# Language-model tower on 8 cores: three groups of rows turned by VectorE and two transfers through HBM instead of by TensorE, and a front in another order

## The chip, the cores and the metric

The program runs on the 8 cores of one Trainium2 chip. The 32 sequences are shared out four to a core; the cores exchange nothing, and every core holds all weights. The metric is the device time of one execution in microseconds (us), which is that of the slowest core.

## The reference, cut to what matters

Each token id picks a row of 256 numbers out of a table, times a keep factor (`h`). Two residual blocks follow:

```
h  = weight[ids] * keep[ids]                       # 32 x 512 x 256
n1 = layernorm(h)
u  = conv4(n1 @ in_w[:512].T) + conv_b             # causal, 4 taps, per channel; res = n1 @ in_w[512:].T
g  = u * sigmoid(softplus(u @ dt_w.T + dt_b))
y[t] = 0.9 * y[t-1] + 0.1 * g[t]
h  = h + y @ out_w.T + res
n2 = layernorm(h)
xd = blocks of 32 of n2, scaled by their maximum / 7.5 and rounded to a 6-bit float grid, scaled back
h  = h + xd @ q(ffn_w).T + ffn_b                   # ffn_w quantised in the same way
```

All of it is fp32. The kernel gets there with TensorE's one-pass format by splitting an operand into a high part and the remainder (`_hi`, `_lo`) and adding three products: hi*hi, hi*lo, lo*hi.

## The kernel before, in words

A core works through its sequences 0 to 3, each of 512 tokens (4 chunks of 128). There is no planner: the program gives each engine its own list of calls, in an order written out by hand near the end of each engine's block, and semaphores tie the lists together. An engine takes its list strictly in order, so a call that waits holds up all that stand behind it.

For one sequence s the chain is: POOL gathers the rows by an indirect DMA (`gather`, L325); ACT applies the keep factor (`mask_rows`, L522); layernorm gives `n1`, tokens on partitions. The projections need channels on partitions, so TensorE turns `n1` in 8 blocks of 128x128 into PSUM (`transpose_n1`, L1132, into `psU`). ACT copies that into `nT_hi` (`split_nT`, L561), DVE subtracts to give `nT_lo` (L842). TensorE makes u (`in_proj`, L1207 to L1214), four tiles m of 128 channels; ACT does the first tap (`first_tap`, L568), DVE the other three of each tile (`convolve`, L853), ACT `u_hi` (`split_u`, L575), POOL `u_lo` (L373). TensorE makes the gate's argument (`dt_proj`, for the last sequence in halves, `last_dt_proj`), ACT its tanh (`tanh`, L580; `last_tanh`, L593), DVE the product g (`gate`, L862; `last_gate`, L870), ACT and POOL split it (`split_g`). TensorE applies `out_w` (`out_proj`, `last_out_proj`), DVE runs the recurrence (`scan`, L882), TensorE brings it back to tokens and adds the residual part (`merge`, in `psO`), DVE adds h (`add_h`, L891) and takes statistics.

For the second block ACT makes `n2` (`normalise2`, L606), DVE does `block_max` (L928), `block_scale` (L934), `inverse_scale`, `round_to_grid` (L947, into `q8`) and `dequantise` (L955, into `xd`). TensorE turns `xd` of sequences 0 and 1 in 8 blocks into `psU` (`transpose_all_xd`, L1151); ACT and DVE split it into `xT_hi` (L612) and `xT_lo` (L961); TensorE multiplies (`linear`, L1386 to L1388); DVE adds the result (`add_linear`, L968). POOL adds the bias (`add_bias`, L411). The last two sequences take another way (`transpose_xd`, `last_linear`), which the change leaves alone.

The sequences overlap: while TensorE is in the projections of s, the second block of s-2 or s-1 runs on the other engines. Each of the psU tiles is freed by the readers of what was turned into it. SP issues the loads at the start and the stores at the end of each sequence, and waits in between. The weights' `_lo` parts are made while the kernel runs: `in_lo` on DVE, `dt_lo` (four calls `dt_proj_lo(k)`, L337) on POOL.

Of the kernel before, what the change touches and what calls it, by code (L numbers as in the profile page):

```python
# [1556 lines left out]
```

## Time and profile before

| | us |
|---|---|
| median of 3 runs (154.47 to 155.48) | 154.54 |
| the profiled execution | 155.78 |
| its span on the slowest core, core 1 | 154.0 |
| span of the other seven cores | 151.5 to 152.0 |
| TensorE busy on core 1 | 136.7 (89%) |
| VectorE busy | 116.7 (76%) |
| ScalarE, GpSimd busy | 84.1, 90.9 |

The profiled execution took 1.78 us more than its span, and 1.24 us more than the median. All rows are of core 1 unless they say otherwise. Times count from the span's start. PE is TensorE, DVE VectorE, ACT ScalarE, POOL GpSimd, SP the engine that only issues transfers.

### The profile page before, as it was taken

To read this page: it belongs to the slowest core of one execution; us is meant where nothing else is said; L and a number is where in the kernel's file an instruction comes from. 1 tells how busy PE (TensorE), PEld (TensorE's weight loads), DVE (VectorE), ACT (ScalarE), POOL (GpSimd) and SP (SyncE) were. 2 spreads that over 40 slices of the span, in tenths; PEclk is the share of its full clock that TensorE was granted. 3 is DMA by queue.
4 is the path that set the end of the run, shared out by engine and by line. 5 is a ranking of instruction groups with operands and counts; after the bars stand their busy time and mean duration, and the time that the engine had idled before them with its cause. 6 is when DMAs were issued, how large, how long until landed. Compare 5 with 4: busy or idle time off the path is not lost.

```text
span 154.0 us, 2217 instructions; the slowest of 8 cores (151.5 to 154.0 us)
## 1 busy us (share of the span) xinstructions
PE 136.7 (89%) x788; PEld 118.9 (77%) x788; DVE 116.7 (76%) x202; ACT 84.1 (55%) x162; POOL 90.9 (59%) x104
## 2 busy tenths in 40 slices
PE   0095996979899999999999989999999999999990
PEld 0083995857688789878789778987999989999770
DVE  0155339999799998999999945799999444997950
ACT  3254368659699765559881448653423297005530
POOL 5752798898899880838993623629626266040260
PEclk9999999999999999999999999999999999999999
DMA  4765136600310011000000000000300000030016
GB/s 47 237 135 187 47 103 196 111 6 7 95 36 2 0 37 35 0 0 0 0 4 0 0 0 0 0 4 0 136 0 0 4 0 2 4 136 0 2 44 228
DMA packets 5035, 7.12 MB, mean 46 GB/s; under 512 B 800, under 2 KB 3744, under 8 KB 5024
## 3 DMA queue, kind: packets, MB, share of 16 engines
q1 hardware_dynamic: 4112, 4.86, 10.3%
q0 software_dynamic: 768, 2.11, 6.0%
q8 instruction: 6, 0.10, 0.3%
q14 instruction: 5, 0.04, 0.1%
q10 hardware_dynamic: 144, 0.01, 0.1%
HBM read 4.88 MB, written 2.10 MB: 45 GB/s over the span
## 4 chain that ended last, share of the span: by engine, by line
PE 59%; DVE 24%; DMA 5%; ACT 3%; issue 3%; POOL 3%; DVEq 0%; ACTq 0%
DVE u L853 10%; DMA rows<-table,ids 4%; PE psT L1301 2%; PE psT L1300 2%; PE psT L1304 2%; PE psU L1207 2%; PE psU L1214 2%; PE psU L1208 2%; POOL rows L325 2%; PE psO L1320 2%; PE psO L1321 2%; PE psO L1322 2%; PE psO L1416 2%; PE psT L1230 2%; PE psZ L1229 2%
## 5 line engine op out<-in xcount | busy, mean ns | idle before, releaser
L853 DVE SCALAR_TENSOR_TENSOR u<-psU,smalls,u 128x511 f32<-128x511 f32 (+2 forms) x36 | 25.8, 744 | 3.3 <-ACT u L568 2.8
L373 POOL TENSOR_TENSOR u_lo<-u,u_hi 128x512 fp32r<-128x512 f32 x16 | 21.7, 1366 | 7.6 <-ACT u_hi L575 7.0
L379 POOL TENSOR_TENSOR g_lo<-g,g_hi 128x512 fp32r<-128x512 f32 x12 | 15.8, 1336 | 12.4 <-ACT g_hi L586 12.4
L325 POOL DMA_INDIRECT rows<-table,ids x16 | 17.4, 1087 | 5.1 <-issue 3.2
L575 ACT ACTIVATE u_hi<-u 128x512 fp32r<-128x512 f32 x16 | 10.0, 632 | 12.5 <-DVE u L853 12.2
L568 ACT ACTIVATE u<-psU,smalls 128x512 f32<-128x512 f32 x12 | 9.3, 780 | 7.7 <-PE psU L1214 6.4
L1104 PE MATMUL psZ<-ident 128*128 128x128 f32 x20 | 4.8, 428 | 7.6 <-DMA rows<-table,ids 7.6
L1229 PE MATMUL psZ<-u_hi,dt_hi 128*128 128x512 f32 x24 | 9.8, 407 | 1.2 <-ACT u_hi L575 1.2
L1104 PEld LDWEIGHTS psZ<-ident 128*128 128x128 f32 x20 | 4.5, 331 | 7.6 <-issue 7.6
L522 ACT ACTIVATE rows<-rows 128x256 f32<-128x256 f32 x16 | 7.8, 505 | 3.9 <-DMA rows<-table,ids 3.9
L1229 PE MATMUL psT<-u_hi,dt_hi 128*128 128x512 f32 x24 | 9.7, 403 | 0.0
L1320 PE MATMUL psO<-in_hi,nT_hi 128*128 128x256 f32 x32 | 9.6, 300 | 0.0
L1300 PE MATMUL psT<-g_hi,ow_hi 128*128 128x512 f32 x24 | 9.6, 400 | 0.0
L1301 PE MATMUL psT<-g_hi,ow_lo 128*128 128x512 f32 x24 | 9.5, 396 | 0.0
L1304 PE MATMUL psT<-g_lo,ow_hi 128*128 128x512 f32 x24 | 9.5, 396 | 0.0
L1230 PE MATMUL psT<-u_hi,dt_lo 128*128 128x512 f32 x24 | 9.5, 396 | 0.0
L1230 PE MATMUL psZ<-u_hi,dt_lo 128*128 128x512 f32 x24 | 9.5, 396 | 0.0
L538 ACT ACTIVATE n<-rows,nmr,rstd 128x256 f32<-128x256 f32 x14 | 7.5, 595 | 3.1 <-POOL nmr L366 2.3
L1321 PE MATMUL psO<-in_lo,nT_hi 128*128 128x256 f32 x32 | 9.0, 282 | 0.0
L1322 PE MATMUL psO<-in_hi,nT_lo 128*128 128x256 f32 x32 | 9.0, 281 | 0.0
L853 DVE SCALAR_TENSOR_TENSOR u<-psO,smalls,u 128x511 f32<-128x511 f32 (+2 forms) x12 | 8.7, 742 | 0.2
L403 POOL TENSOR_TENSOR rstd<-ve,neg_half 128x2 f32<-128x2 f32 x2 | 2.3, 1149 | 11.0 <-DVE ve L923 11.0
(206 smaller groups left out, 451.0 us busy)
## 6 DMA issues: line engine op xcount, KB each, us to landing
dt_stage<-dt_wT SPq DMA_DIRECT2D x4, 256.0 KB, 3.2
out<-h SPq DMA_DIRECT2D x2, 512.0 KB, 2.9
g<-in_wT SPq DMA_DIRECT2D x2, 384.0 KB, 5.2
ow_stage<-out_wT SPq DMA_DIRECT2D x1, 512.0 KB, 4.4
out<-h SPq DMA_DIRECT2D x2, 256.0 KB, 2.3
rows<-table,ids POOLq DMA_INDIRECT x16, 3.2
h<-ffn_w SPq DMA_DIRECT2D x1, 256.0 KB, 4.7
out<-dt_stage SPq DMA_DIRECT2D x1, 256.0 KB, 2.5
```

Source lines behind the costliest of these rows:

```text
L325: pool.indirect_dma_start(out=rows[:, s, c, :], out_offset=None, in_=table, in_offset=at).then_inc(done, 16)
L373: pool.tensor_tensor(u_lo[:, m, :], u[:, m, :], f32(u_hi[:, m, :]), ALU.subtract).then_inc(u_lo_ready[m], 1)
L379: pool.tensor_tensor(g_lo[:, m, :], g[:, m, :], f32(g_hi[:, m, :]), ALU.subtract).then_inc(g_lo_ready[m], 1)
L853: dve.scalar_tensor_tensor(u[:, m, back:T], u_psum_tile(s, m)[:, 0:T - back], conv_w[:, m, TAPS - 1 - back:TAPS - back], u[:, m, back:T], ...
L1229: pe.matmul(z_psum_tile(m), dt_hi[:, k, o], u_hi[:, k, :], start=(k == 0), stop=False)
L1230: pe.matmul(z_psum_tile(m), dt_lo[:, k, o], u_hi[:, k, :], start=False, stop=False)
L1300: pe.matmul(psT[:, d, :], ow_hi[:, k, o], g_hi[:, k, :], start=(k == 0), stop=False)
L1301: pe.matmul(psT[:, d, :], ow_lo[:, k, o], g_hi[:, k, :], start=False, stop=False)
L1304: ins = pe.matmul(psT[:, d, :], ow_hi[:, k, o], g_lo[:, k, :], start=False, stop=(k == M - 1))
L1320: pe.matmul(psO[:, c, :], nT_hi[:, s % 2, k, t], in_hi[:, k, RES], start=(start and k == 0), stop=False)
L1321: pe.matmul(psO[:, c, :], nT_hi[:, s % 2, k, t], in_lo[:, k, RES], start=False, stop=False)
L1322: ins = pe.matmul(psO[:, c, :], nT_lo[:, s % 2, k, t], in_hi[:, k, RES], start=False, stop=(stop and k == KD - 1))
```

## The change

Part one: the turning of `n1` of sequence 3 and of `xd` of sequences 0 and 1. TensorE's three groups of 8 transposes are gone. ACT now writes `n1` of sequence 3 and `n2` of sequences 0 and 1 with the columns in another order; DVE turns all 32x32 blocks of [128, 1024] with one instruction each (`turn_n1`, `turn_blocks`); the result is written to a buffer in HBM (from SP for `n1`, from ACT's queue for `xd`) and read back by four transfers from SP, one per 32 partitions, in 1 KB pieces, which puts the blocks where they belong. `split_nT(3)` and `split_xT` then read SBUF instead of PSUM.

```diff
+        x_blocks, n_blocks, nT = (t[:].rearrange("p a b -> p (a b)") for t in (linear_copy, xT_2, xT_3))
+        xT = sb("xT", [P, C * D])
+        turned_n = nc.dram_tensor("turned_n", (P, C * D), F32, kind="Internal").ap()
+        turned_x = nc.dram_tensor("turned_x", (P, C * D), F32, kind="Internal").ap()
...
+            def load_blocks(to, turned, loaded):
+                for q in range(QUARTERS):
+                    blocks = turned.rearrange("(a j) (q n) -> q j a n", a=QUARTERS, q=QUARTERS)[q]
+                    sp.dma_start(to[q * BLOCK:(q + 1) * BLOCK, :].rearrange("j (a n) -> j a n", a=QUARTERS),
+                                 blocks).then_inc(loaded, 16)
+            def reorder_n():
+                sp.wait_ge(n_turned, 1)
+                sp.dma_start(turned_n, n_blocks).then_inc(n_written, 16)
+                sp.wait_ge(n_written, 16)
+                load_blocks(nT, turned_n, nT_loaded)
+            def reorder_x(s):
+                sp.wait_ge(x_written, 16 * (s + 1))
+                if s > 0:
+                    sp.wait_ge(xT_lo_ready, s)
+                load_blocks(xT, turned_x, xT_loaded)
...
+            reorder_n()
+            reorder_x(0)
             sp.wait_ge(result_ready, 1)
             store(0)
+            reorder_x(1)
...
+            def write_turned(s):
+                act.wait_ge(x_turned, s + 1)
+                act.dma_start(turned_x, x_blocks).then_inc(x_written, 16)
             def split_xT(s):
-                act.wait_ge(xd_turned, s + 1)
-                act.activation(xT_hi[:], psU[:], ACT.Copy).then_inc(xT_hi_ready, 1)
+                act.wait_ge(xT_loaded, QUARTERS * 16 * (s + 1))
+                act.activation(by_token(xT_hi[:]), xT_by_token, ACT.Copy).then_inc(xT_hi_ready, 1)
...
+            def turn_n1():
+                dve.wait_ge(n1_ready, NSEQ)
+                dve.transpose(n_blocks, flat(n1[:])).then_inc(n_turned, 1)
+            def turn_blocks(s):
+                dve.wait_ge(xd_ready, s + 1)
+                if s > 0:
+                    dve.wait_ge(x_written, 16 * s)
+                dve.transpose(x_blocks, flat(xd[:])).then_inc(x_turned, 1)
             def split_xT(s):
                 dve.wait_ge(xT_hi_ready, s + 1)
-                dve.tensor_tensor(xT_lo[:], psU[:], f32(xT_hi[:]), ALU.subtract).then_inc(xT_lo_ready, 1)
+                dve.tensor_tensor(by_token(xT_lo[:]), xT_by_token, f32(by_token(xT_hi[:])),
+                                  ALU.subtract).then_inc(xT_lo_ready, 1)
...
-            transpose_n1(3)
             dt_proj(2, (2, 3), (0, 1))
-            transpose_all_xd(0)
             for m in range(M):
                 dt_proj(2, (m,), (2, 3))
-            linear(0)
 
             in_proj_hi(3, 0)
             in_proj_hi(3, 1)
             in_proj_lo(3, 0)
             in_proj_lo(3, 1)
             out_proj(2)
+            linear(0)
...
             merge(2, 0)
             merge(2, 1)
-            transpose_all_xd(1)
```

With it go changes of order. On DVE, `turn_n1` stands after `dequantise(0)`, `turn_blocks(0)` after the convolution of sequence 2; `split_nT(3)` after `gate(2, 0)`, `split_xT(0)` after `gate(2, 3)`, the block work of sequence 1 behind `convolve(3, 0 and 1)`, and `dequantise(1)` and `turn_blocks(1)` behind `convolve(3, 2 and 3)`. On POOL:

```diff
             split_g(2, 3)
-            add_bias(1)
             split_u(3, 0)
             split_u(3, 1)
+            add_bias(1)
             split_u(3, 2)
```

Part two, the front: `dt_lo` of k = 0 and 1 is made on DVE, between `first_split_nT(1)` and the first convolution; on POOL the gathers of sequences 2 and 3 stand together behind the `u_lo` of the sequence before; ACT's `mask_rows` of 2 and 3 move back accordingly (that of 3 now ahead of `first_tap(2, 0)`); TensorE's first products are reordered without adding or removing one, so that `in_lo` is needed later.

```diff
             gather(1, range(0, C))
-            dt_proj_lo(0)
-            dt_proj_lo(1)
-            gather(2, range(0, 1))
             split_u(0, 0)
-            gather(2, range(1, 2))
+            dt_proj_lo(2)
             split_u(0, 1)
-            dt_proj_lo(2)
+            split_u(0, 2)
             moments1()
             inverse_root1(1)
-            split_u(0, 2)
             dt_proj_lo(3)
             split_u(0, 3)
-            gather(2, range(2, C))
-            gather(3, range(0, 2))
+            gather(2, range(0, C))
```

Three places in the order. First POOL, from the `g_lo` of sequence 2 to the statistics behind the `u_lo` of sequence 3 (`h<-h,bias` is `add_bias(1)`, `x4` four calls in a row); before:

```order
L379 TENSOR_TENSOR g_lo<-g,g_hi 128x512 x4
L411 TENSOR_TENSOR h<-h,bias 128x1024
L373 TENSOR_TENSOR u_lo<-u,u_hi 128x512 x4
L392 TENSOR_TENSOR nm<-mv,minus 128x4
L393 TENSOR_TENSOR ve<-mv,eps 128x4
```

And now:

```order
L424 TENSOR_TENSOR g_lo<-g,g_hi 128x512 x4
L418 TENSOR_TENSOR u_lo<-u,u_hi 128x512 x2
L456 TENSOR_TENSOR h<-h,bias 128x1024
L418 TENSOR_TENSOR u_lo<-u,u_hi 128x512 x2
L437 TENSOR_TENSOR nm<-mv,minus 128x4
```

`add_bias(1)` has moved behind two of the four `u_lo`.

Second DVE, from the end of `convolve(3, 0 and 1)` (before) and from `round_to_grid(1)` (now) to `add_h(2, 0)`, with `scanned` the recurrence of sequence 2 and `h<-h,psO` `add_linear(0)`; before:

```order
L955 SCALAR_TENSOR_TENSOR xd<-q,bscale 128x1024
L968 TENSOR_TENSOR h<-h,psO 128x1024
L882 SCALAR_TENSOR_TENSOR scanned<-decay,psT 128x512 x2
L853 SCALAR_TENSOR_TENSOR u<-psU,smalls,u 128x511
L853 SCALAR_TENSOR_TENSOR u<-psU,smalls,u 128x510
L853 SCALAR_TENSOR_TENSOR u<-psU,smalls,u 128x511
L853 SCALAR_TENSOR_TENSOR u<-psU,smalls,u 128x509
L853 SCALAR_TENSOR_TENSOR u<-psU,smalls,u 128x510
L853 SCALAR_TENSOR_TENSOR u<-psU,smalls,u 128x509
L891 TENSOR_TENSOR h<-rows,psO 128x512
```

And now:

```order
L1021 SCALAR_TENSOR_TENSOR q<-n,brecip 128x1024
L956 SCALAR_TENSOR_TENSOR scanned<-decay,psT 128x512 x2
L1051 TENSOR_TENSOR h<-h,psO 128x1024
L927 SCALAR_TENSOR_TENSOR u<-psU,smalls,u 128x511
L927 SCALAR_TENSOR_TENSOR u<-psU,smalls,u 128x510
L927 SCALAR_TENSOR_TENSOR u<-psU,smalls,u 128x511
L927 SCALAR_TENSOR_TENSOR u<-psU,smalls,u 128x509
L927 SCALAR_TENSOR_TENSOR u<-psU,smalls,u 128x510
L927 SCALAR_TENSOR_TENSOR u<-psU,smalls,u 128x509
L1031 SCALAR_TENSOR_TENSOR xd<-q,bscale 128x1024
L1039 STREAM_TRANSPOSE linear_copy<-xd 128x1024
L965 TENSOR_TENSOR h<-rows,psO 128x512
```

The rounding has come behind the first half of the convolution, dequantising behind the second, and the turn (`STREAM_TRANSPOSE`) is new between it and `add_h`.

Third ACT, from the last `u_hi` of sequence 3 to its last `g_hi` (`psZ<-psZ` and `psT<-psT` are `last_tanh`, `xT_hi` is `split_xT(1)`); before:

```order
L575 ACTIVATE u_hi<-u 128x512 x2
L612 ACTIVATE xT_hi<-psU 128x1024
L593 ACTIVATE psZ<-psZ,gate_b 128x256 x2
L593 ACTIVATE psT<-psT,gate_b 128x256 x2
L599 ACTIVATE g_hi<-g 128x2x256
L593 ACTIVATE psZ<-psZ,gate_b 128x256 x2
L599 ACTIVATE g_hi<-g 128x2x256
L593 ACTIVATE psT<-psT,gate_b 128x256 x2
L599 ACTIVATE g_hi<-g 128x2x256 x2
```

And now:

```order
L626 ACTIVATE u_hi<-u 128x512 x2
L667 DMA turned_x<-linear_copy 128x1024
L644 ACTIVATE psZ<-psZ,gate_b 128x256 x2
L644 ACTIVATE psT<-psT,gate_b 128x256 x2
L650 ACTIVATE g_hi<-g 128x2x256
L644 ACTIVATE psZ<-psZ,gate_b 128x256 x2
L650 ACTIVATE g_hi<-g 128x2x256
L671 ACTIVATE xT_hi<-xT 128x1024
L644 ACTIVATE psT<-psT,gate_b 128x256 x2
L650 ACTIVATE g_hi<-g 128x2x256 x2
```

`xT_hi` has gone from ahead of the four tanh to ahead of the last of them, and the write to HBM stands where it was.

## Rows read from the trace of the kernel before

**Rows 1.** Page: busy time of each engine, then the chain's shares by engine.

```profile
PE 136.7 (89%) x788; PEld 118.9 (77%) x788; DVE 116.7 (76%) x202; ACT 84.1 (55%) x162; POOL 90.9 (59%) x104
...
PE 59%; DVE 24%; DMA 5%; ACT 3%; issue 3%; POOL 3%; DVEq 0%; ACTq 0%
```

**Rows 2.** Timeline of PE: start, duration, line, out<-in, count, [idle before <-releaser].

```profile
39.25 0.47 PE L1207 MATMUL psU<-nT_hi,in_hi 128*128 128x512 f32 x1 [0.70 <-DVE nT_lo L842]
...
84.68 1.06 PE L1132 MATMUL psU<-ident,n 128*128 128x128 f32 x8
...
89.00 1.07 PE L1151 MATMUL psU<-ident,xd 128*128 128x128 f32 x8 [0.46 <-DVE nT_lo L842]
...
95.52 0.28 PE L1386 MATMUL psO<-ffn_hi,xT_hi 128*128 128x256 f32 x1
...
98.39 0.39 PE L1207 MATMUL psU<-nT_hi,in_hi 128*128 128x512 f32 x1
...
129.17 0.28 PE L1386 MATMUL psZ<-ffn_hi,xT_hi 128*128 128x256 f32 x1
```

**Rows 3.** Chain of waits: start, share of the path, what.

```profile
116.38 0.87 PE psU L1151 x8
```

**Rows 4.** Timeline of DVE, front and sequence 0's weights.

```profile
22.04 4.54 DVE L853 SCALAR_TENSOR_TENSOR u<-psU,smalls,u 128x511 f32<-128x511 f32 x6 [2.37 <-ACT u L568]
...
63.21 0.68 DVE L800 TENSOR_TENSOR xT<-xT,linear_copy 128x512 f32<-128x512 f32 x1
63.93 1.82 DVE L802 TENSOR_TENSOR h<-h,xT 128x512 f32<-128x512 f32 x1
```

**Rows 5.** Timeline of POOL.

```profile
63.91 2.99 POOL L379 TENSOR_TENSOR g_lo<-g,g_hi 128x512 fp32r<-128x512 f32 x2
...
104.22 2.39 POOL L411 TENSOR_TENSOR h<-h,bias 128x1024 f32<-128x1024 f32 x1
```

**Rows 6.** Page, costliest groups: count, then busy, mean ns of one, idle before.

```profile
L373 POOL TENSOR_TENSOR u_lo<-u,u_hi 128x512 fp32r<-128x512 f32 x16 | 21.7, 1366 | 7.6 <-ACT u_hi L575 7.0
```

**Rows 7.** Timeline of ACT, sequence 3.

```profile
115.28 0.63 ACT L575 ACTIVATE u_hi<-u 128x512 fp32r<-128x512 f32 x1 [0.80 <-DVE u L853]
117.29 1.03 ACT L612 ACTIVATE xT_hi<-psU 128x1024 fp32r<-128x1024 f32 x1 [1.38 <-PE psU L1151]
...
125.84 0.81 ACT L593 ACTIVATE psT<-psT,gate_b 128x256 f32<-128x256 f32 x2
```

**Rows 8.** Timeline of DVE, sequence 3 and the block work of sequence 1.

```profile
97.02 1.22 DVE L928 TENSOR_REDUCE amax<-n 128x32 f32<-128x1024 f32 x1 [1.31 <-ACT n L606]
...
99.21 0.95 DVE L934 TENSOR_SCALAR bscale<-amax 128x32 f32<-128x32 f32 x1
...
100.58 1.22 DVE L947 SCALAR_TENSOR_TENSOR q<-n,brecip 128x1024 fp8e4<-128x1024 f32 x1
101.74 4.28 DVE L853 SCALAR_TENSOR_TENSOR u<-psU,smalls,u 128x511 f32<-128x511 f32 x6
105.94 1.76 DVE L955 SCALAR_TENSOR_TENSOR xd<-q,bscale 128x1024 f32<-128x1024 fp8e4 x1
107.62 1.21 DVE L968 TENSOR_TENSOR h<-h,psO 128x1024 f32<-128x1024 f32 x1
108.75 2.32 DVE L882 TENSOR_TENSOR_SCAN scanned<-decay,psT 128x512 f32<-128x512 f32 x2
...
115.17 0.68 DVE L891 TENSOR_TENSOR h<-rows,psO 128x512 f32<-128x512 f32 x1
...
118.35 1.22 DVE L961 TENSOR_TENSOR xT_lo<-psU,xT_hi 128x1024 fp32r<-128x1024 f32 x1
...
122.42 0.69 DVE L870 SCALAR_TENSOR_TENSOR g<-psZ,u 128x512 f32<-128x512 f32 x1 [2.14 <-ACT psZ L593]
```

**Rows 9.** Page, DMA issues: queue, count, KB each, us from issue to landing.

```profile
out<-h SPq DMA_DIRECT2D x2, 512.0 KB, 2.9
...
ow_stage<-out_wT SPq DMA_DIRECT2D x1, 512.0 KB, 4.4
```

More of the change, by code:

```diff
@@ L456, in _ @@
             split_u(1, 3)
-            gather(3, range(2, C))
+            gather(3, range(0, C))
             inverse_root2(0)
@@ L557, in split_nT @@
             def split_nT(s):
+                if s == LAST:
+                    act.wait_ge(nT_loaded, QUARTERS * 16)
+                    act.wait_ge(merged[1], s - 1)
+                    act.activation(by_token(nT_hi[:, s % 2]), nT_by_token, ACT.Copy).then_inc(nT_hi_ready, 1)
+                    return
                 act.wait_ge(n1_turned, s)
@@ L657, in _ @@
             split_nT(1)
-            mask_rows(2, range(0, 2))
             tanh(0, 0)
@@ L665, in _ @@
             tanh(0, 3)
+            mask_rows(2, range(0, 2))
             split_g(0, 2)
@@ L680, in _ @@
             tanh(1, 1)
-            mask_rows(3, range(0, 2))
             split_g(1, 0)
@@ L685, in _ @@
             tanh(1, 2)
+            mask_rows(3, range(0, 2))
+            tanh(1, 3)
             mask_rows(3, range(2, C))
-            tanh(1, 3)
             first_tap(2, 0)
@@ L708, in _ @@
             tanh(2, 2)
-            normalise2(1)
-            split_g(2, 1)
-            split_g(2, 2)
-            tanh(2, 3)
-            first_tap(3, 0)
-            first_tap(3, 1)
-            split_g(2, 3)
+            split_g(2, 1)
+            tanh(2, 3)
+            split_xT(0)
+            split_g(2, 2)
+            first_tap(3, 0)
+            split_g(2, 3)
+            first_tap(3, 1)
+            normalise2(1)
             split_u(3, 0)
@@ L722, in _ @@
             split_u(3, 3)
-            split_xT(1)
+            write_turned(1)
             last_tanh(0, 0)
@@ L728, in _ @@
             last_split_g(0, 1)
+            split_xT(1)
             last_tanh(1, 1)
@@ L1028, in _ @@
             dequantise(0)
+            turn_n1()
             convolve(2, 2, 2, 3, 2, 3, 3)
+            turn_blocks(0)
             add_h(1, 0)
@@ L1034, in _ @@
             variance2(1)
+            gate(2, 0)
             split_nT(3)
-            split_xT(0)
-            gate(2, 0)
             gate(2, 1)
             gate(2, 2)
+            gate(2, 3)
+            split_xT(0)
+            convolve(3, 0, 0, 1, 0, 1, 1)
             block_max(1)
-            gate(2, 3)
             block_scale(1)
@@ L1044, in _ @@
             round_to_grid(1)
-            convolve(3, 0, 0, 1, 0, 1, 1)
-            dequantise(1)
-            add_linear(0)
             scan(2, 0)
             scan(2, 1)
+            add_linear(0)
             convolve(3, 2, 2, 3, 2, 3, 3)
+            dequantise(1)
+            turn_blocks(1)
             add_h(2, 0)
@@ L1056, in _ @@
             variance2(2)
+            split_bias()
+            last_gate(0, 0)
+            last_gate(0, 1)
+            last_gate(1, 0)
+            last_gate(1, 1)
             split_xT(1)
-            split_bias()
-            for half in range(2):
-                last_gate(half, 0)
-                last_gate(half, 1)
             scan(LAST, 0, 0)
```

94 lines of the change are left out of this document (62 added, 32 removed).

## The prediction, made before the changed kernel had run

> **What bounds the kernel now.** I read the page's busy times and its chain first, then the timeline of PE for its gaps, then the timelines of the engines that PE waits for. PE is busy 89% of the span and carries 59% of the chain; DVE carries 24% at 76% busy [rows 1]. From the start of the second sequence's projection (39.25) to the end of the last halves PE runs nearly without a gap: the two waits that matter here are 0.70 us at 39.25 and 0.46 us at 89.00, both for DVE's `nT_lo`, which frees psU [rows 2]. The reader is to see that PE sets the pace but that DVE is close behind: ahead of the first `last_gate` it is idle 2.14 us, waiting for ACT's tanh [rows 8], so DVE may be delayed by about that much against PE before it becomes the bound.
>
> The second thing to see is a conflict between DVE and POOL. L800 and L802 are the same instruction (two SBUF inputs, 128x512), yet take 0.68 and 1.82 us [rows 4]; the second begins just after POOL's `g_lo` has begun [rows 5], a pair of which takes 2.99 us; one alone is about 1.3 (the like, `u_lo`, has a mean of 1.37 with such waits in it [rows 6]). So an instruction of this kind waits until POOL's running one has ended, and POOL's next one waits for it in turn. The same is seen where `dequantise(1)` (1.76 us) meets `add_bias(1)`, begun at 104.22 and 2.39 long: it ends about 1.1 after POOL's end [rows 5, 8]. `block_scale(1)`, on 32 columns, takes 0.95 us behind a `g_lo` [rows 8]. Instructions that read PSUM, such as `convolve`, show none of it.
>
> **What is taken off PE.** Each group of 8 transposes is worth 0.87 us on the chain [rows 3]; the other two last the same 1.06 to 1.07 on the timeline [rows 2]. Three of them are 2.61, and the wait of 0.46 at 89.00 goes with its cause: 3.07 us. `linear(0)` (95.52 to 98.39, 2.87 us [rows 2]) is moved, not saved.
>
> **The front.** The two `dt_lo` on DVE (0.68 each, by L800) fit into its idle 2.37 us ahead of the first convolution [rows 4], so they cost nothing; without that cover it would be 1.4. POOL is two such instructions freer early on, and `u_lo(0, 2)` comes sooner. The most that can come of it is the 0.70 of PE's wait [rows 2]; below, a loss of some tenths is possible, since ACT's `mask_rows(3)` now stands ahead of `first_tap(2, 0)`, on which DVE's long run of convolution and block work starts. I take a gain of 0.2, with 0 to 0.7 as ends.
>
> **The turn of n1.** `turn_n1` stands ahead of `convolve(2, 2 and 3)`, 4.2 us of work by the like of 101.74 to 105.94 [rows 8], which ended about where PE turned `n1` (84.68). A turn is in no row; the nearest are DVE's one-input reduction of 128x1024, 1.22 us, and `q` of the same size, 1.22 [rows 8]. I take 1.2, with 0.6 (nothing excludes two columns a step) and 2.5 (held by a POOL instruction of 1.3 first) as ends. So it ends near 81.7. A trip is a write of 512 KB, for which the stores stand at 2.9 us, and four reads, together 512 KB in 1 KB pieces like the load of `ow_stage`, 4.4 us in one transfer [rows 9]; four on one queue may overlap to less. I take 2.9 + 0.1 + 4.0 = 7.0, ends 5.8 and 8.9. `nT_hi` can start near 88.7 and take 1.0 [rows 7]. PE wants it at `in_proj(3)`, now 98.39 - 2 x 0.87 - 0.46 - 2.87 - 0.2 = 93.1. The cover is about 3 us. Behind it in ACT's queue stands `tanh(2, 0)`, which is wanted about then too. I cost this trip at nothing. `xd(0)` likewise: `linear(0)` now stands behind `out_proj(2)`.
>
> By the Trainium skill (VectorE: DVE Perf Modes, Rules for kernel authors) a 128x128 transpose belongs on TensorE where PSUM will do as its destination. By the rows a group costs PE 0.87 and DVE 1.2 plus a trip of 7.0, which speaks for the rule on price; but the price falls on PE in one case and beside it in the other. By the rule the sum keeps only the front, 154.3; by the rows it goes on as follows. The Vector Engine (DVE) Microarchitecture Reference of the Trainium skill (3.8, the reshape front-end) lets a turn run at one element per cycle and lane: at 0.96 GHz an estimate of 1.07 us for 1024, which would make the sum 0.1 less a turn.
>
> **DVE from the third sequence on** decides. In step with PE, ACT's queue holds `tanh(2, 3)`, `split_xT(0)`, `split_g(2, 2)` and `first_tap(3, 0)`: 0.6 + 1.0 + 0.6 + 0.6 by the rows of their sizes [rows 7], from 93.2 to 96.0; up to 0.9 more, because `nT_lo` now stands between the first two gates. I take 96.6 for the start of `convolve(3, 0 and 1)` (before: 101.74). From there, DVE does:
> - the convolution, 4.2 (101.74 to 105.94), to 100.8; `amax` 1.2, to 102.0 [rows 8].
> - `block_scale(1)`. `u_hi(3, 1)` takes 0.63 [rows 7] behind the convolution, so POOL has begun `u_lo(3, 1)` at about 101.6; at 1.37 by its mean [rows 6] it ends at 103.0, and holds `block_scale` until then. POOL's next instruction is now `add_bias(1)`, 2.39 us, to 105.4; `round_to_grid`, two SBUF inputs, is held by it and ends 1.1 later, at 106.5. Before, `q` took its 1.22 at once, as POOL had nothing to do [rows 8].
> - both scans 2.3, `add_linear(0)` 1.1, the convolution 4.2: 114.1.
> - `dequantise(1)` behind `u_lo(3, 2)`, 1.7: 115.8. `turn_blocks(1)`, 1.2: 117.0.
> - `add_h(2)` and its statistics 3.2 (115.17 to 118.35 [rows 8]), the bias 0.8 (what is left of the time to the idle 2.14 after `xT_lo`): 121.0, the first `last_gate`. Before: 122.42. So of PE's 3.27 DVE passes on 1.4.
>
> **The turn of xd(1)** takes the rest. Turned at 117.0, the trip of 7.0 ends at 124.0. ACT holds `split_xT(1)` there, with the last `last_tanh` queued behind: 1.0 + 0.8 [rows 7], then DVE's `last_gate` 0.7 [rows 8], at 126.5, then `xT_lo`. It reads SBUF now, where before it read PSUM; if it gets ahead of POOL's next `g_lo`, it ends 1.2 later, 127.7; if not, 1.3 more, 129.0. The two become ready within 0.1 us of each other, so I take the middle: `linear(1)` starts between 127.8 and 129.1, where before it started at 129.17 [rows 2]. The rest of the program is as before and follows it. The end comes 0.1 to 1.4 us sooner, 0.7 in the middle.
>
> **The sum.** -3.07 (PE) - 0.2 (front) + 1.9 (DVE's new run up to the first `last_gate`) + 0.7 (trip and `xT_lo`, net) = -0.7. Against the profiled execution that is 155.78 - 0.7 = 155.1; it was 1.24 above the median, so the median comes to 154.54 - 0.7 = 153.8. Its own range: 153.0 to 154.8.
>
> **The rivals.**
> - *PE stays the bound.* `add_bias(1)` does not hold `round_to_grid`, because POOL or DVE is some tenths elsewhere; that saves 1.9 to 2.8 us of DVE. Then the gates meet the tanh and `linear(1)` starts at 129.17 - 3.27 = 125.9, or 1.3 later behind `g_lo`: -3.2 to -1.9, 152.0 in the middle. For it: the busy share of PE, and that the sum of such waits is a matter of tenths. Against it: `block_scale` falls 0.4 behind the start of `u_lo(3, 1)` by any start of the convolution, as both hang on its end.
> - *The turns are held by POOL too, and the kernel gets slower.* Place: `turn_n1` behind `ffn_lo`, `turn_blocks(0)` and `turn_blocks(1)` behind a `u_lo` each, just begun. Price: 1.3 at the last, on both the gates and the trip, and about 1.0 of the first two at `first_tap(3, 0)`: 2.3 on top of the forecast, +1.6, or 156.1. It decides from the point where the last turn ends 0.7 later than 117.0. For it: one-input instructions can be held too (`bscale`). Against it: the reduction of 1024 columns is also one, and its row shows no such wait [rows 8]. The rule of the Trainium skill above, that such transposes go to TensorE, would come true in this way.
> - *The trip is slow:* no row shows a read of what was just written. At 8.9 `xT(1)` is 1.9 later and all behind it: +1.2, 155.7.
>
> **Chances.** Forecast 0.44, PE stays the bound 0.28, turns held 0.20, slow trip 0.08. A measurement of this kernel tells a difference of about 1% (1.55 us) from none. Faster by over 1% (below 153.0): the first rival and the low edge of the forecast, 0.33. Slower by over 1% (above 156.1): half of the turns held, and two troubles together, 0.18. Within: 0.49. The range goes from 151.6, inside the first rival, to 156.6, above the second's middle; some 0.1 lies out on either side.
>
> **What would show it.** In the changed profile: PE without transposes between 80 and 120; `STREAM_TRANSPOSE` at 1.2; from the end of `convolve(3, 1)` to the end of `q` 5.7 us, with `add_bias` beneath; the first `last_gate` 1.4 earlier and PE waiting for it in `last_out_proj(0)`; the trip at 7.0; ACT idle ahead of `split_xT(1)`; a PE wait for `xT_lo` at `linear(1)`. Wrong would make it above all a `q` of 1.2, a turn of over 2, or a trip of other than 6 to 8 us.

## The result, and the profile of the changed kernel

The change is slower: 156.73 us, median of four runs (156.31 to 161.48), against 154.52 for the kernel before; ratio 1.0139, 95% interval 1.0105 to 1.0173. (One run, 161.48, was disturbed on one die; ratios here leave such runs out, and every run more than 1.5% above the fastest of its kernel, so that where a kernel scatters its ratio flatters it against the median, which is of all runs.) The forecast was 153.8, with a range to 156.6. The profiled run took 156.67, on core 0, with a span of 154.8.

The page after: busy times, the clock that TensorE was granted in 40 slices, the chain's shares.

```profile
PE 135.5 (87%) x764; PEld 116.9 (75%) x764; DVE 123.7 (80%) x207; ACT 83.3 (54%) x162; POOL 88.3 (57%) x102
...
PEclk9999999999999999999999999999999985799998
...
PE 42%; DVE 31%; DMA 10%; issue 8%; ACT 3%; POOL 3%; SPq 1%; DVEq 0%; ACTq 0%
```

PE lost 17 points of the chain [rows 1]; DVE, DMA and "issue" took them. The 24 transposes are gone, yet PE is busy only 1.2 us less: what it does takes longer where PEclk shows 8, 5, 7. The timeline of PE on core 0, the slowest of this run (columns as in [rows 2]), has the gaps:

```profile
34.77 0.47 PE L1288 MATMUL psU<-nT_hi,in_hi 128*128 128x512 f32 x1 [0.32 <-DVE nT_lo L916]
...
93.34 0.50 PE L1383 MATMUL psT<-g_hi,ow_hi 128*128 128x512 f32 x1 [0.23 <-ACT g_hi L637]
95.21 0.50 PE L1387 MATMUL psT<-g_lo,ow_hi 128*128 128x512 f32 x1 [1.14 <-POOL g_lo L424]
120.79 0.38 PE L1370 MATMUL psU<-g_lo,ow_hi 128*128 128x256 f32 x1 [0.65 <-POOL g_lo L430]
122.02 0.39 PE L1370 MATMUL psU<-g_lo,ow_hi 128*128 128x256 f32 x1 [0.27 <-POOL g_lo L430]
127.40 0.55 PE L1469 MATMUL psZ<-ffn_hi,xT_hi 128*128 128x256 f32 x1 [3.23 <-issue]
127.75 0.42 PE L1470 MATMUL psZ<-ffn_lo,xT_hi 128*128 128x256 f32 x1
127.97 0.41 PE L1471 MATMUL psZ<-ffn_hi,xT_lo 128*128 128x256 f32 x1
```

The waits from 93 on add up to 5.5 us (0.4 of it was there before), about what PE had gained: 3.07 for the groups, and 2.4 at `in_proj(1)` (34.77, where core 0 of before began at 37.16). The new one of 3.23 stands ahead of `linear(1)`; before, PE went into it without a wait [rows 2]. The profile names no releaser for it ("issue"); by the program, `linear(1)` waits for `xT_lo(1)`, which ends 0.1 us ahead of it (below). The same place on core 1 of the same run:

```profile
125.54 0.36 PE L1469 MATMUL psZ<-ffn_hi,xT_hi 128*128 128x256 f32 x1 [2.85 <-issue]
125.73 0.28 PE L1470 MATMUL psZ<-ffn_lo,xT_hi 128*128 128x256 f32 x1
125.85 0.28 PE L1471 MATMUL psZ<-ffn_hi,xT_lo 128*128 128x256 f32 x1
```

Here two products start 0.12 us apart, on core 0 it is 0.22. The windows of both cores show why (us, busy time and instructions of PE, PEld, DVE, ACT and POOL, then PEclk, DMA share, GB/s; core 0 first):

```profile
125.00:130.00 5.00, 2.60 (x12) 2.63 (x13) 4.93 (x7) 2.60 (x5) 3.44 (x2) 0.64 0.00 0
130.00:135.00 5.00, 5.00 (x32) 5.00 (x32) 2.63 (x3) 0.00 (x0) 0.00 (x0) 0.68 0.00 0
135.00:140.00 5.00, 5.00 (x41) 4.72 (x40) 4.35 (x10) 0.97 (x2) 1.80 (x2) 1.00 0.30 108
...
125.00:130.00 5.00, 4.46 (x38) 4.49 (x38) 4.90 (x8) 0.82 (x2) 1.58 (x1) 1.00 0.00 0
130.00:135.00 5.00, 5.00 (x43) 4.87 (x42) 4.90 (x11) 0.35 (x1) 1.79 (x2) 1.00 0.31 108
```

On core 0 the granted clock, 1.00 until then, falls behind the idle time, from the level of 2.4 GHz to that of 1.2, and is back at 1.00 from 135 on; on core 1 it holds. Such a drop of the granted clock is called a fall from here on. By core, "tail" being the time from the start of `linear(1)` to the end of the span:

| core | before: `in_proj(1)` | `linear(1)` | tail | after: `in_proj(1)` | wait | `linear(1)` | mean clock 125-130, 130-135 | tail |
|---|---|---|---|---|---|---|---|---|
| 0 | 37.16 | 127.07 | 24.8 | 34.77 | 3.23 | 127.40 | 0.64, 0.68 | 27.4 |
| 1 | 39.25 | 129.17 | 24.8 | 34.24 | 2.85 | 125.54 | 1.00, 1.00 | 24.9 |
| 2 | 36.40 | 126.30 | 25.2 | 35.28 | 2.78 | 126.09 | 0.73, 0.93 | 26.5 |
| 3 | 36.86 | 126.76 | 24.9 | 33.83 | 2.96 | 125.11 | 0.66, 1.00 | 26.7 |
| 4 | 36.77 | 126.64 | 25.2 | 35.98 | 2.69 | 127.51 | 0.76, 0.90 | 26.6 |
| 5 | 37.19 | 126.99 | 25.0 | 34.85 | 2.87 | 125.78 | 0.66, 1.00 | 26.4 |
| 6 | 36.49 | 126.31 | 25.2 | 34.52 | 3.16 | 126.06 | 0.74, 0.91 | 26.6 |
| 7 | 36.90 | 126.76 | 25.0 | 35.18 | 2.54 | 127.11 | 0.85, 0.81 | 26.4 |

With tails of 24.9 the latest core would end at 127.51 + 24.9 = 152.4, and the run take 154.3, as before. That hides two things that cancel: `in_proj(1)` starts 0.8 to 5.0 us earlier (2.1 between the middle cores), but from there to `linear(1)` it is now 90.8 to 92.6 us, against 89.8 to 89.9 before. So up to `linear(1)` the turns cost 0.9 to 2.7 us, and the front covers it.

Why the wait is there: timeline of DVE on core 0, then of POOL, then of ACT.

```profile
81.43 1.24 DVE L1039 STREAM_TRANSPOSE linear_copy<-xd 128x1024 f32<-128x1024 f32 x1
...
93.99 4.29 DVE L927 SCALAR_TENSOR_TENSOR u<-psU,smalls,u 128x511 f32<-128x511 f32 x6
...
100.77 2.98 DVE L1021 SCALAR_TENSOR_TENSOR q<-n,brecip 128x1024 fp8e4<-128x1024 f32 x1
...
113.01 1.25 DVE L1039 STREAM_TRANSPOSE linear_copy<-xd 128x1024 f32<-128x1024 f32 x1
...
118.03 0.67 DVE L944 SCALAR_TENSOR_TENSOR g<-psZ,u 128x512 f32<-128x512 f32 x1
...
124.97 2.33 DVE L1043 TENSOR_TENSOR xT_lo<-xT,xT_hi 128x1024 fp32r<-128x1024 f32 x1
```

```profile
80.81 2.73 POOL L418 TENSOR_TENSOR u_lo<-u,u_hi 128x512 fp32r<-128x512 f32 x2 [3.48 <-ACT u_hi L626]
...
100.26 2.39 POOL L456 TENSOR_TENSOR h<-h,bias 128x1024 f32<-128x1024 f32 x1
...
124.95 3.48 POOL L430 TENSOR_TENSOR g_lo<-g,g_hi 128x512 fp32r<-128x512 f32 x2 [2.98 <-ACT g_hi L650]
```

```profile
86.04 1.06 ACT L607 ACTIVATE nT_hi<-xT 128x1024 fp32r<-128x1024 f32 x1 [3.86 <-DMA xT<-turned_n]
...
91.71 1.06 ACT L671 ACTIVATE xT_hi<-xT 128x1024 fp32r<-128x1024 f32 x1 [0.39 <-DMA xT<-turned_x]
...
122.57 1.06 ACT L671 ACTIVATE xT_hi<-xT 128x1024 fp32r<-128x1024 f32 x1 [1.96 <-DMA xT<-turned_x]
123.54 0.79 ACT L644 ACTIVATE psT<-psT,gate_b 128x256 f32<-128x256 f32 x2
```

`q` lasts 2.98 under `add_bias` (before 1.22 [rows 8]); the last turn ends at 114.3, and ACT waits for its trip until 122.57, 8.3 later; the last tanh and gate queue behind; `xT_lo` begins 0.02 after POOL's `g_lo` and takes 2.33 instead of 1.22, to 127.30. Earlier on, `split_xT(0)` (91.71) waits for its trip too, 9.0 after its turn's end at 82.67, and `convolve(3, 0)` starts 2.28 behind it; on all eight cores it starts 2.28 or 2.29 behind `split_xT(0)`, and that 0.02 after its last read has landed.

### The profile page after: what moved, and what is told of

Its sections match the earlier page's. It is cut to its first block, busy times and chain, and to the rows that moved or that the text cites. A ratio compares the mean times of both kernels' runs of the same rounds, so it can differ in the third digit from the quotient of the medians.

```text
span 154.8 us, 2186 instructions; the slowest of 8 cores (150.4 to 154.8 us)
## 1 busy us (share of the span) xinstructions
PE 135.5 (87%) x764; PEld 116.9 (75%) x764; DVE 123.7 (80%) x207; ACT 83.3 (54%) x162; POOL 88.3 (57%) x102
## 4 chain that ended last, share of the span: by engine, by line
PE 42%; DVE 31%; DMA 10%; issue 8%; ACT 3%; POOL 3%; SPq 1%; DVEq 0%; ACTq 0%
DVE u L927 12%; DMA rows<-table,ids 3%; DVE scanned L956 3%; PE psZ L1193 3%; DMA turned_x<-linear_copy 3%; DVE xd L1031 3%; PE psT L1387 2%; DMA xT<-turned_x 2%; PE psT L1383 2%; PE psT L1384 2%; PE psO L1499 2%; POOL g_lo L430 2%; DVE stats L979 1%; DMA ids<-x 1%; PE psZ L1469 1%
## 5 line engine op out<-in xcount | busy, mean ns | idle before, releaser
L424 POOL TENSOR_TENSOR g_lo<-g,g_hi 128x512 fp32r<-128x512 f32 x12 | 16.6, 1394 | 6.3 <-ACT g_hi L637 6.2
L369 POOL DMA_INDIRECT rows<-table,ids x16 | 16.3, 1018 | 5.5 <-issue 4.0
L662 ACT ACTIVATE n<-dt_stage,nmr,rstd 128x256 f32<-128x256 f32 x4 | 2.2, 593 | 13.5 <-POOL nmr L450 13.5
```

Source lines behind the costliest of these rows:

```text
L369: pool.indirect_dma_start(out=rows[:, s, c, :], out_offset=None, in_=table, in_offset=at).then_inc(done, 16)
L424: pool.tensor_tensor(g_lo[:, m, :], g[:, m, :], f32(g_hi[:, m, :]), ALU.subtract).then_inc(g_lo_ready[m], 1)
```

## The experiments

**Theories.** (A) PE's idle time ahead of `linear(1)`, 2.5 to 3.2 us, costs twice: it gives PE's gain back, and TensorE's clock falls behind it. (B) The tail is long for what DVE, POOL or the DMAs do in it. (C) The front is at fault. All ratios are to the kernel before, measured beside them on the same chip (154.3 to 154.5).

| kernel | median us | ratio, 95% interval | runs in the ratio |
|---|---|---|---|
| front_only | 153.63 | 0.9941 (0.9908 to 0.9974) | 7 of 10 |
| turns_only | 159.06 | 1.0286 (1.0229 to 1.0342) | 4 of 4 |
| fill_gap | 159.18 | 1.0251 (1.0161 to 1.0342) | 3 of 4 |
| fill_half | 157.36 | 1.0102 (1.0056 to 1.0147) | 6 of 11 |
| gap_before | 160.48 | 1.0386 (1.0342 to 1.0430) | 4 of 5 |
| lo_first | 155.86 | 1.0047 (1.0009 to 1.0085) | 6 of 10 |
| n2_first | 154.38 | 0.9921 (0.9880 to 0.9962) | 6 of 10 |
| bias_later | 154.30 | 0.9994 (0.9965 to 1.0024) | 9 of 10 |
| n2_bias | 152.84 | 0.9888 (0.9841 to 0.9935) | 3 of 4 |
| xd1_on_pe | 154.65 | 0.9988 (0.9957 to 1.0019) | 8 of 10 |
| xd1_bias | 155.13 | 0.9887 (0.9831 to 0.9943) | 2 of 10 |
| late_split | 157.88 | 1.0176 (1.0110 to 1.0242) | 3 of 4 |
| xd1_late_bias | 152.42 | 0.9878 (0.9843 to 0.9912) | 4 of 4 |
| n2_bias_late | 152.24 | 0.9867 (0.9810 to 0.9924) | 4 of 4 |
| n2_bias_n1pe | 151.95 | 0.9849 (0.9803 to 0.9895) | 7 of 8 |
| n2_bias_tanh | 161.71 | none (its two lowest of five: 155.14, 156.14) | none |

**The two halves of the change.** *front_only*: the kernel before with the hunks on `dt_lo`, the gathers, `mask_rows` and PE's first products. *turns_only*: the other hunks.

> The kernel before with the front alone (two dt_lo on VectorE, gathers behind the u_lo's, the order of PE's first products, the masks); no row is turned on VectorE. Recorded prediction: the front is worth 0.2 us, so 154.3. From the trace of the change (in_proj(1) starts 2.4 earlier than before on core 0, of which 1.5 is counted from the first product of the front): PE sets the pace up to linear(1) here, so 1.3 to 1.8 comes through: 152.7 to 153.2. If the front is what makes the change slow, it is 156 or more.

> The three turned groups with the front of before. If the wait ahead of linear(1) and the fall of TensorE's clock behind it make the loss, both are here as well: PE waits 2 to 3 us at linear(1), the granted clock is below 0.9 in the 5 us after it on most cores, and the time is 157 to 158.3 (the 1.5 of the front is missing). If the loss comes from the front or from both together, the turns alone give the gain of my sum, 153.5 to 154.5.

The front alone is a gain of 0.9 by the ratio and 0.7 by the medians, less than the 1.3 to 1.8 expected; C falls. The turns alone cost 4.4, a little more than expected, and 2.7 to 3.8 us of wait at `linear(1)` are there on seven cores, with a fall behind it on six of those (tails 26.4 to 27.6; 25.1 on the core that did not fall). The eighth, core 2, waited only 0.56 there: it had lost its time and its clock (0.79 and 0.53) at 95 to 105 instead.

**Is it the clock?** *fill_gap* and *fill_half*: dummy products in the gap.

```diff
             last_out_proj(0)
+            keep_clock(psO[:, 0, 0:P], FILL)        # 24, then 11
             linear(1)
```

> The change, with 24 products of the identity (128 columns each, some 2.8 us at the full clock, results not used) on PE between last_out_proj(0) and linear(1): nothing comes sooner, PE is only not idle. Clock theory: linear(1) starts where it did (125.1 to 127.4 by core), the granted clock stays at 1.00 behind it, the tail from there to the end is 24.9 on every core instead of up to 27.4, and the time is 154.2 (153.6 to 154.8). Rival (the tail is long for what DVE, POOL or the DMAs do in it): 156.7 as the change, tail 27.4.

> As fill_gap, with 11 of the identity products instead of 24: in fill_gap each took 0.22 us, not the 0.12 I had reckoned, so the 24 lasted 5.5 us and pushed linear(1) back by 2.3. 11 last 2.4 us and fit into the wait of 2.5 to 3.2. Clock theory: linear(1) starts as in the change (some 0.1 to 0.8 us of wait left), the granted clock stays 1.00 in the 5 us behind it and the tail from linear(1) to the end is 24.9 on every core; where no core loses time earlier, 153.5 to 154.5. Rival (the tail is long for other reasons): tails of 25.5 to 27.4 remain, 156.7.

Timeline of PE, core 3 of fill_half:

```profile
125.03 2.62 PE L1194 MATMUL psO<-ident 128*128 128x128 f32 x22
128.39 0.36 PE L1470 MATMUL psZ<-ffn_hi,xT_hi 128*128 128x256 f32 x1 [0.75 <-issue]
128.58 0.28 PE L1471 MATMUL psZ<-ffn_lo,xT_hi 128*128 128x256 f32 x1
128.70 0.28 PE L1472 MATMUL psZ<-ffn_hi,xT_lo 128*128 128x256 f32 x1
```

The first of the two overfilled the gap (5.5 us of products), so its time says nothing, but its tails do: 24.8 to 25.3 on all eight cores, and 24.8 to 25.2 in fill_half. No clock fell behind `linear(1)` in either. B falls for the change. The time itself missed my 153.5 to 154.5: the ratio came down only from 1.0139 to 1.0102, and the two intervals overlap. Other falls, further up at 95 to 105, were there (two of eight cores in the profiled run of fill_gap, four in that of fill_half, at 158.43), and `linear(1)` starts no earlier than in the change.

*gap_before* puts such a gap into the kernel before:

```diff
             last_out_proj(0)
+            pe.wait_ge(brecip_ready, 3)
             linear(1)
```

> The reverse: the kernel before, with one wait added on PE ahead of linear(1), for VectorE's reciprocal of the third sequence, which ended at 130.25 where linear(1) began at 127.07; so PE idles about 3.1 us there, and nothing else is changed. Clock theory: the granted clock falls behind the idle time on most cores, the tail from linear(1) to the end goes from 24.8 to 26.5 to 27.4, and the time to 159 to 160.5. Rival (an idle PE costs its own length only): tail 24.8 or less, time at most 157.4.

Timeline of PE on core 7, then the window 130 to 135 of core 0 and of core 7:

```profile
130.56 0.58 PE L1386 MATMUL psZ<-ffn_hi,xT_hi 128*128 128x256 f32 x1 [3.07 <-DVE brecip L940]
130.94 0.41 PE L1387 MATMUL psZ<-ffn_lo,xT_hi 128*128 128x256 f32 x1
131.15 0.41 PE L1388 MATMUL psZ<-ffn_hi,xT_lo 128*128 128x256 f32 x1
```

```profile
130.00:135.00 5.00, 5.00 (x44) 5.00 (x43) 2.34 (x4) 0.00 (x0) 0.00 (x0) 1.00 0.08 25
...
130.00:135.00 5.00, 4.44 (x21) 4.44 (x22) 1.70 (x3) 0.00 (x0) 0.00 (x0) 0.50 0.00 0
```

All eight cores waited the same 3.07; five fell (tails 26.4 to 28.4), three did not (25.1 to 25.5). The kernel lost 6.1 us by a wait of 3.1, as expected. So the second half of A is shown from both sides: the clock falls behind such a wait, and the tail grows with it. How much of the change's own loss is the clock's, and how much comes of the late `linear(1)`, the times do not part. What makes one core fall and the next not is not settled, since the wait was the same.

**What makes the wait.** *lo_first* puts `split_xT(1)` ahead of the last gate on DVE; *n2_first* also the third sequence's `normalise2` ahead of `split_xT(1)` on ACT and its `block_max` ahead of it on DVE.

```diff
             last_gate(1, 0)
+            split_xT(1)
             last_gate(1, 1)
-            split_xT(1)
```

> The change, with VectorE's xT_lo(1) ahead of the last last_gate instead of behind it, where it starts before POOL's g_lo and VectorE is idle anyhow. Both theories: xT_lo takes 1.2 instead of 2.33 and linear(1) starts 2.2 to 2.4 earlier; the wait of PE at linear(1) is 0.5 to 1.0 instead of 3. Clock theory: with so short a wait the clock holds as well and the end comes 2.3 + up to 2.5 earlier: 152.0 (151.4 to 152.8). Rival (clock has no part): 154.4.

> The change with all three groups on VectorE, xT_lo(1) ahead of the last last_gate as in lo_first, and the third sequence's normalise2 ahead of split_xT(1) on ScalarE (which waits 1.3 to 2.0 for the trip there) with its block_max in VectorE's idle time ahead of xT_lo. In lo_first linear(1) came 2.3 earlier but the tail grew from 24.9 to 26.6 with the clock at 1.00; my reading: block_max waited 1.5 for that normalise2, so VectorE set the tail. If so the tail is 24.8 to 25.5 here, linear(1) starts 0 to 0.5 later than in lo_first, and a core without an early loss spans 148.5 to 150; 154.0 to 155.0, by the cores whose clock falls in out_proj(2). Rival (PE and not VectorE sets that tail): tail 26.5, 155.9.

Timeline of DVE, core 1 of lo_first:

```profile
121.95 1.23 DVE L1043 TENSOR_TENSOR xT_lo<-xT,xT_hi 128x1024 fp32r<-128x1024 f32 x1 [2.30 <-ACT xT_hi L671]
...
126.45 1.22 DVE L1002 TENSOR_REDUCE amax<-n 128x32 f32<-128x1024 f32 x1 [1.50 <-ACT n L662]
```

`xT_lo` takes 1.23, PE waits at most 0.8 and no clock falls behind `linear(1)`. But the time, 155.86, missed the 152.0 expected and the rival's 154.4 as well: the tail is 26.4 to 26.8 at full clock, as DVE's `amax` waits for `n`. With that moved, tails are 24.8 to 25.6, and the kernel is 2.2% below the change by the ratios, 1.5% by the medians; 154.38 is as expected.

*bias_later* moves `add_bias(1)` alone; *n2_bias* does it on top of n2_first.

```diff
             split_u(3, 1)
-            add_bias(1)
             split_u(3, 2)
             split_u(3, 3)
+            add_bias(1)
```

> The change with nothing but add_bias(1) moved on GpSimd behind split_u(3,3). If the hold of round_to_grid alone makes the change slow: q 1.2, the last turn 1.8 earlier, the wait at linear(1) below 1.5 on all cores, few falls of the clock behind it, 153.0 to 154.5. If the order at the end counts as much (xT_lo(1) behind the last gate and GpSimd's g_lo, 2.33 instead of 1.2): the last turn is 1.8 earlier all the same, but PE comes to the wait earlier too, the wait stays above 2, the clock falls on several cores, and the time is 154.5 to 156.

> As n2_first, and add_bias(1) on GpSimd behind split_u(3,3) instead of behind split_u(3,1), so that round_to_grid(1) finds GpSimd idle. The prediction's reading (an instruction of VectorE with two SBUF inputs waits for GpSimd's running one): q takes 1.2 instead of 2.98, the last turn and the xd(1) trip come 1.8 earlier, no wait at linear(1), 0.5 to 1.5 us less than n2_first. Rival (q is long for another reason): q stays at 2.98, time as n2_first.

Timeline of DVE, then of POOL, core 3 of n2_bias:

```profile
98.79 1.23 DVE L1021 SCALAR_TENSOR_TENSOR q<-n,brecip 128x1024 fp8e4<-128x1024 f32 x1
```

```profile
110.38 2.41 POOL L456 TENSOR_TENSOR h<-h,bias 128x1024 f32<-128x1024 f32 x1
```

`q` is back at 1.23, so the hold was `add_bias`. In bias_later too `q` takes 1.22 or 1.23 on every core. This one call, moved two places, takes the whole loss away (0.9994, as expected): waits at `linear(1)` of 0 to 2.1 us, on three cores above the 1.5 expected, and on no core a fall behind them. n2_bias is 1.5 below n2_first by the medians, as expected, with 0.9 of wait left on every core.

*xd1_on_pe* gives the group of `xd(1)` back to PE; *xd1_bias* also moves `add_bias(1)`.

```diff
             merge(2, 1)
+            transpose_all_xd()        # 8 transposes of xd(1) into psU, split from there as before
```

> The change, with xd(1) turned on PE again as before (8 transposes, split out of PSUM), and n1 and xd(0) still through VectorE and HBM. If the way of xd(1) (turn, trip, ScalarE, xT_lo held by POOL) is what makes PE wait at linear(1): that wait is gone (below 0.5), the clock holds, PE pays 0.87 for the group; linear(1) starts at 123.4 to 125, and the time is 152 to 153.5. Rival (the loss comes from all of VectorE's added work, or from n1 and xd(0)): still above 155.

> As xd1_on_pe, with add_bias(1) moved as in n2_bias. In xd1_on_pe PE waited 1.55 for xd(1) at its transposes on core 4. If the hold of round_to_grid by add_bias is what made xd(1) late, that wait goes, and with it 1.0 to 1.5 us: 153.2 to 153.7. Rival: wait and time stay, 154.6.

In xd1_on_pe no core waits at `linear(1)`, every tail is 24.8 to 25.0. It still only equals the kernel before, and at 154.65 misses the 152 to 153.5 expected, though PE does two groups less and has the new front, worth 0.9: as the queues stand, n1 and `xd(0)` off PE together cost 0.7 (0.9988 against 0.9941) where I had them save two groups. In that 0.7 is a wait of PE for `xd(1)` at its transposes, 1.5 to 1.6 on seven cores, from the `q` that `add_bias` holds (2.96 to 2.98). In xd1_bias that wait is gone, but its ratio rests on two runs of ten; 155.13, the median of all, is the better number, and misses the 153.2 to 153.7 expected. On its slowest core PE waits 2.14 for `g_hi` in `out_proj(2)` and the clock is 0.63 and 0.69 behind it.

**The early trips.** What is left are falls of the clock between 95 and 105. PE and then ACT on core 4 of lo_first:

```profile
95.61 0.50 PE L1383 MATMUL psT<-g_hi,ow_hi 128*128 128x512 f32 x1 [2.13 <-ACT g_hi L637]
97.48 0.79 PE L1387 MATMUL psT<-g_lo,ow_hi 128*128 128x512 f32 x1 [1.13 <-POOL g_lo L424]
98.07 0.63 PE L1383 MATMUL psT<-g_hi,ow_hi 128*128 128x512 f32 x1
98.50 0.63 PE L1384 MATMUL psT<-g_hi,ow_lo 128*128 128x512 f32 x1
```

```profile
93.98 1.06 ACT L671 ACTIVATE xT_hi<-xT 128x1024 fp32r<-128x1024 f32 x1 [1.89 <-DMA xT<-turned_x]
```

ACT waits for the trip of `xd(0)` with `split_g(2, 2)` queued behind; PE, in `out_proj(2)`, waits for that, and its products go from 0.40 to 0.63 us. *late_split* moves `split_xT(0)` behind those splits on ACT, and behind the next convolution on DVE; *xd1_late_bias* and *n2_bias_late* do so on xd1_bias and n2_bias.

```diff
-            split_xT(0)
             split_g(2, 2)
             first_tap(3, 0)
             split_g(2, 3)
             first_tap(3, 1)
+            split_xT(0)
```

> The change, with split_xT(0) moved behind split_g(2,2), first_tap(3,0), split_g(2,3) and first_tap(3,1) on ScalarE, and behind convolve(3,0 and 1) on VectorE. If the wait of ScalarE for the trip of xd(0) is what makes PE wait in out_proj(2) (1 to 3.2 us on cores whose trips are long, in lo_first core 4 with the clock at 0.53 to 0.85 behind it), those waits fall below 1.2 on all cores and no clock falls between 90 and 105; PE may wait up to 1.5 for xT_lo(0) ahead of linear(0) instead. The wait at linear(1) stays, so 155.5 to 156.5. Rival: the trip of n1 is what delays the gates (nT_hi stands ahead of the first tanh on ScalarE); then the waits in out_proj(2) and the falls stay on the same share of cores, 156.7.

> As xd1_bias, with split_xT(0) moved behind the gates' splits as in late_split. There it took away the waits of PE for g_hi in out_proj(2) and the falls of the clock behind them, and paid with a later xd(1) trip, which does not exist here. If the trip of xd(0) in ScalarE's queue is what is left of the loss: no core with a clock below 0.95 between 90 and 105, spans of 148.5 to 150.5 on all cores, 151.8 to 152.8, faster than both kernels. Rival (VectorE's later xT_lo(0) costs as much): 153.5 as xd1_bias.

> As n2_bias, with split_xT(0) behind the gates' splits on ScalarE and behind convolve(3,0 and 1) on VectorE, as in late_split. If xd(0)'s trip in ScalarE's queue makes the waits in out_proj(2): they are gone (no wait for g_hi, g_lo below 0.4). VectorE's xT_lo(0), 1.2, now lies on the way to the last turn, so the wait at linear(1) goes from 0.9 to about 2 and eats most of it: 152.3 to 153.8. If it is n1's trip: waits as in n2_bias, and 1.2 worse, 153.8 to 154.5.

In all three no core waits for `g_hi` there and no clock falls between 90 and 105. On the change itself this is no gain, and 157.88 is above the 155.5 to 156.5 expected: DVE's `xT_lo(0)` is now in the way of `xd(1)`, and the wait at `linear(1)` grows to 2.1 to 4.9. On xd1_bias, which has no such wait, it is one: 152.42, as expected, against 155.13, with spans of 148.5 to 150.4 on all cores. n2_bias_late, 152.24, can't be told from n2_bias, as the intervals overlap; its wait at `linear(1)` stayed at 0.9 to 1.4, not 2 as I expected.

Which trip is it? *n2_bias_tanh* moves two tanh ahead of `split_nT(3)` on ACT, so that n1's trip holds no gate; *n2_bias_n1pe* gives n1 back to PE.

```diff
-            split_nT(3)
             tanh(2, 0)
             tanh(2, 1)
+            split_nT(3)
```

> As n2_bias, with the first two tanh of the third sequence ahead of split_nT(3) on ScalarE, which waits 2.4 to 4.4 us there for n1's trip. If that queue place delays the gates: waits in out_proj(2) below 0.5 on all cores, time 151.3 to 152.3. If xd(0)'s trip alone does it: waits as in n2_bias, 152.8.

> As n2_bias, with n1 turned on PE as before (8 transposes, split out of PSUM), xd(0) and xd(1) still through VectorE and HBM. If n1's trip on ScalarE ahead of the tanh's is what makes PE wait in out_proj(2): those waits (0.2 to 1.14 in n2_bias, with 1 to 2 us more for g_hi on a core now and then) fall below 0.3, PE pays 0.9 to 1.3 for the group, and the time is 152.3 to 153.2, with no clock falls. If it is xd(0)'s trip: waits as in n2_bias and the group on top, 153.5 to 154.5.

ACT on core 7 of n2_bias_tanh; then the write of `xd(0)` and SP's reads on core 1 of n2_bias, and the same two of n2_bias_n1pe:

```profile
87.01 1.05 ACT L607 ACTIVATE nT_hi<-xT 128x1024 fp32r<-128x1024 f32 x1
...
94.07 1.06 ACT L671 ACTIVATE xT_hi<-xT 128x1024 fp32r<-128x1024 f32 x1 [2.93 <-DMA xT<-turned_x]
```

```profile
83.82 0.33 ACTq L667 DMA_DIRECT2D turned_x<-linear_copy  x1
...
81.17 1.75 SPq L312 DMA_DIRECT2D xT<-turned_n  x4
88.06 1.72 SPq L312 DMA_DIRECT2D xT<-turned_x  x4
```

```profile
80.99 0.33 ACTq L655 DMA_DIRECT2D turned_x<-linear_copy  x1
...
83.75 1.76 SPq L312 DMA_DIRECT2D xT<-turned_x  x4
```

With the tanh's freed, ACT has no wait for n1, but waits up to 3.1 for `xd(0)` instead (2.93 here; 0.1 to 0.5 in n2_bias, behind its wait for n1), and five of eight cores fall. Its two lowest runs are above both theories: n1's place in ACT's queue is not it. With n1 on PE every wait in `out_proj(2)` is gone, and this kernel has the lowest median of all, 151.95, faster than before and than the change, though PE does a group more; its interval overlaps that of n2_bias.

So the wait is ACT's for `xd(0)`, as late_split shows, and n1 off PE is what makes `xd(0)` late. The traces show three ways. n1's four reads run while `xd(0)` is being written: from the write's issue to the first read, which waits for its landing, it is 4.2 us in n2_bias (3.2 to 4.4 over the cores), and 2.7 to 2.8 on every core without n1's trip. `turn_n1` is ahead of `turn_blocks(0)` on DVE, which without it starts 18.2 instead of 19.3 us behind `in_proj(2)`. And PE with the group to do comes to `out_proj(2)` 1.1 later, at 30.5 instead of 29.5. Which of them counts for most is not parted.

## Why the prediction was wrong

- *The groups and the turns.* As worked out: no transposes between 80 and 120, each turn 1.23 to 1.25. `turn_blocks(0)` ran under a `u_lo` at 1.24, so the rival in which POOL holds the turns falls; that the time came out near its 156.1 is chance.
- *The front* was mis-sized: 0.2 taken, with 0.70 as the most; 0.9 measured alone, and `in_proj(1)` 2.1 earlier between the middle cores. I had left out that PE's first products were reordered too; which part of the front does it was not tried. Between turns_only and the change `in_proj(1)` is 2.2 apart in the same way, so their 2.3 is the front coming through whole; why less of it comes through without the turns is open.
- *DVE's walk* came true: from the start of `convolve(3, 0)` to the first `last_gate` 24.4 was forecast, 24.0 measured; from its end to that of `q` 5.7 and 5.5; `xT_lo` in the held case. The first rival (q not held) falls with it. The Trainium skill (SBUF — State Buffer, Who interferes with whom) says that a VectorE instruction with two SBUF inputs contends with a GpSimd instruction that reads SBUF, that the contention is an exclusive lock, and that one with at most one SBUF input, outside the two-port modes, does not contend: `q` at 2.98 and 1.23 and the turns agree. One SBUF input alone is no safe sign: `block_scale` has only one and took 0.90 under a `u_lo`, 0.18 with POOL idle.
- *The trips* were 7.0 in the sum. n1's took 7.2 to 8.7 by core, that of `xd(0)` 7.6 to 9.1, the last one 7.6 to 8.3, so the rival of the slow trip (8.9) was in part true. The cost of nothing for n1 and `xd(0)` is a step that failed: I looked only at what PE wants from them, not at the splits queued behind `split_xT(0)` on ACT, nor at the two trips meeting on the DMAs. By the prediction's own numbers the trip of `xd(0)` ends at 81.7 + 4.2 + 1.2 + 7.0 = 94.1, where ACT comes to its split at 93.8, so it had no cover. `convolve(3, 0)` was forecast 57.6 us behind `in_proj(1)`, from 39.25 - 0.2 to 96.6; it starts 57.9 to 59.2 behind it.
- *The end.* "The rest of the program is as before and follows it" is the step that failed most. The text had PE wait at `linear(1)` and gave the wait no length, though its 125.9 (when PE would come) and 127.8 to 129.1 make it 1.9 to 3.2; it was 2.5 to 3.2 us. Behind it the clock fell on seven of eight cores: 1.3 to 2.6 us of tail against the same core before, on the core that sets the time too.
- *Luck.* By the table above the forecast without these falls would have been right to 0.5 us, but not for its reasons: it had the turns save 0.5 up to `linear(1)`, and they cost 0.9 to 2.7, which a front ten times as large as taken covered. On core 0 the steps are, against the sum: the front 2.2 earlier; the early trips 1.7 later, the last trip 1.3, `xT_lo` 0.5 over its middle, the tail 2.6, the rest -0.2. That is 3.7 later together; the span was 154.8, where 0.7 off that of before, 151.9, would be 151.2.
- *The rule of the Trainium skill* (VectorE: DVE Perf Modes, Rules for kernel authors) that such transposes belong on TensorE, with 154.3 by it, was nearer than my sum. The kernel by that rule is front_only, at 0.9941 against the change's 1.0139, so it holds for this change as written. With the queues put right the answer is mixed: n1 on PE and both `xd` beside it gave 0.9849, all three beside it 0.9888, and their intervals overlap.

The Trainium skill (TensorE: Matmul & The Clock Gate, HAM oscillation — how this bites in real kernels) tells of a kernel whose products wait for a DMA again and again and run partly at the lower clock behind it; in this trace one such wait, of a trip through HBM and what queued behind it, was enough, with 0.64 and 0.68 on core 0.

## What to carry to other kernels

Work taken off the engine that sets the pace turns into idle time wherever another engine is next, and an idle TensorE can cost more than the idle time: find the longest of the new waits and shorten that one first (filling it with dummy products kept the clock, but the time hardly moved). When a transfer replaces on-chip work, list what stands behind its waiting reader in that engine's queue, and which other transfers are under way. An instruction moved on GpSimd belongs where VectorE reads PSUM, not beside one of VectorE's with two SBUF inputs: here one `add_bias` was worth 1.4%. And compare a forecast with the trace step by step: in the total alone, two errors that cancel look like a right answer.
